# An attention and mixture-of-experts kernel: one PSUM bank moves from the max pass to the exponential pass

## The chip, the cores and the metric

The kernel runs on one core of one Trainium2 chip. The metric is device time in microseconds (us) of one execution, lower is better. TensorE (PE) multiplies, and writes its results to eight PSUM banks of 128 partitions x 512 float32. VectorE (DVE) and ScalarE (ACT) read them; GpSimd (POOL) works on SBUF, and SyncE (SP) issues most DMAs.

## The reference

```python
x = x + attn(layernorm(x))       # x: 4 x 512 x 128, 16 heads of 8
    # Q = (x Wdq) Wuq, K = (x Wdkv) Wuk, V = (x Wdkv) Wuv
    # softmax(causal(Q K^T / sqrt(8))) V, then Wo
x = x + ffn(layernorm(x))        # 8 experts of 128 x 128, the best 2 per token
    # gates = top-2 of softmax(x Wg + bg), normalised; sum of gate * (x We + be)
```

## The kernel before

There are B = 4 batch rows of S = 512 tokens, I = 8 blocks of 64. A row's 16 heads are worked off in two units of 8, so there are NU = 8 units. Each unit goes through two passes over the scores. The **max pass** computes the scores and reduces them to a maximum per query and head; the maxima are turned and go back by DMA as extra rows of the stacked Q. The **exponential pass** computes the scores again, transposed and already less the maximum, and takes exponentials (ScalarE), which are multiplied by V (the PV step).

A pass of a unit is NF = 24 **fills**. `FILLS` lists them: classes of c = 8 down to 1 key blocks, four fills in each of the classes 8 to 5, two in each of 4 to 1. A fill is one bank: two matmuls with the causal mask (64 or 128 wide) and two or four with Q and K (64 x c wide). `max_fill` writes a bank SM[F % NSM], and `maxima` (line 924) reduces it on VectorE, counting `s_smr`. `att_fill` writes the bank that `att_bank` names, and `exp` (line 769) reads it on ScalarE, counting `s_exp`. Line 518 is the mask and line 524 the product of `max_fill`; 551 and 557 are those of `att_fill`. `max_turn` (534) takes one more turn of the SM banks: it turns the maxima, `shift_high` (ACT, 760) and then `shift_low` (DVE, 931) read them.

The eight banks are three SM, two SA, PV (the sum of the PV step), and MA and MB for projections, transposes and experts.

The order on every engine is written out in loops over slots. The slot n of unit u + 1's max pass holds, on TensorE, `att_fill` of five fills earlier (LAG = 5, so of unit u or of the one before), then `max_fill(u + 1, n)`, then `pv` when a class has ended, then what the tables PREP, POST and MOE set in this slot: transposes (`xT` 465, `x2T` 613), projections (`up` 492), logits (619), experts (642, 648). VectorE has the reduction first and then its chores: layer norm (885 to 903), subtraction and cast of the projections (912, 915), router. Stage s below is the 24 slots in which max unit s is filled; stage 0 has no exponentials, and after stage 7 comes the last exponential unit alone. In the last unit the exponential fills rotate over four banks. The last batch row also uses the old SM and SA banks for its second half.

Of the kernel before, what the change touches and what calls it, by code (L numbers as in the profile page):

```python
# [38 lines left out]

LAG = 5  # L40
PV_BEHIND = 3
NSM = 3
WARM = (4, 3, 2, 1)


# [22 lines left out]
def build(nc, x, W_dq, W_uq, W_dkv, W_uk, W_uv, W_o, We, be, Wg, bg, out):  # L68
# [8 lines left out]
    NU = 2 * B  # L77
    SCALE = float(DK) ** -0.5
    FILLS = fill_plan(I, S)
    NF = len(FILLS)  # L80
# [5 lines left out]
    with ExitStack() as ctx:  # L86
# [3 lines left out]
        def pb(name):  # L90
            return ctx.enter_context(nc.psum_tensor(name, [P, 512], F32))

        def sem(name):
            return ctx.enter_context(nc.semaphore(name))
# [53 lines left out]


        SM = [pb(f"SM{n}") for n in range(NSM)]  # L150
        SA = [pb("SA0"), pb("SA1")]
        PV = pb("PV")
        MA = pb("MA")
        MB = pb("MB")
# [36 lines left out]
        s_exp = sem("exp_done")  # L191
# [65 lines left out]

        def att_bank(u, n):

            return SA[(NF * u + n) % 2] if u < NU - 1 else [SA[0], SA[1], SM[2], SM[1]][n % 4]  # L260

        def post_bank(b, part):

# [8 lines left out]
        def expert_bank(b, k):  # L272

            if b < B - 1:
                return (MA, MB)[k % 2]
            return [MA, MB, SM[2], SA[0], SA[1], PV, SM[0], SM[1]][k]

        def stacked(b):

# [176 lines left out]
        def _(pe):  # L456
# [49 lines left out]
            def max_fill(u, n):  # L506
                b, g, F = u // 2, u % 2, NMF * u + n
                if n == 0 and g == 0:
# [3 lines left out]
                    pe.wait_ge(s_pad[b], 64)  # L512
                if F >= NSM:
                    pe.wait_ge(s_smr, F - NSM + 1)
                c, rows, j0, m = FILLS[n]
                i, bank, k = c - 1, SM[F % NSM], slice(SUB * rows, SUB * rows + SUB)
                for s in range(2):
# [11 lines left out]
            def max_turn(u):  # L529
# [3 lines left out]
                for copy in range(2):  # L533
                    last = pe.matmul(SM[F % NSM][4 * I * copy:4 * I * (copy + 1), 0:P],
                                     MX[:, u % 2, :, :].rearrange("p j i -> p (j i)"), ident[:, :], start=True, stop=True)
                last.then_inc(s_smf, 1)

            def att_fill(u, n):
                b, g, F = u // 2, u % 2, NF * u + n
                if n == 0:  # L540
                    pe.wait_ge(s_sh[u % 2], 64 * (u // 2 + 1))
                if F >= 2 and (u < NU - 1 or n < 2):
                    pe.wait_ge(s_exp, F - 1)
                if u == NU - 1 and n == 2:
                    pe.wait_ge(s_smr, NMF * NU)
                if u == NU - 1 and n >= 4:
                    pe.wait_ge(s_exp, F - 3)
                c, rows, j0, m = FILLS[n]
                i, bank, k = I - c, att_bank(u, n), slice(SUB * rows, SUB * rows + SUB)
                for s in range(2):  # L550
                    pe.matmul(bank[SUB * s:SUB * s + SUB, 0:m * SUB * c].rearrange("p (j w) -> p j w", j=m)[:, :, 0:SUB],  # L551
                              identb[k, k], MSK[k, 1, :].unsqueeze(1).to_broadcast([SUB, m, SUB]),
                              start=True, stop=False, skip_group_check=True)
                for j in range(m):
                    for s in range(2):
                        h = 4 * s + 2 * g + j0 + j
                        last = pe.matmul(bank[SUB * s:SUB * s + SUB, SUB * c * j:SUB * c * (j + 1)],  # L557
                                         KS[k, b, h, SUB * i:SUB * i + SUB], QS[k, b, h, SUB * i:S],
                                         start=False, stop=True, skip_group_check=True)
                last.then_inc(s_saf, 1)  # L560
# [62 lines left out]
            def expert_biases(b, k):  # L623

                t, half = k // 2, k % 2
                n = T * b + t
                if b == 0 and k == 0:
                    pe.wait_ge(s_bin, 48)
                if b < B - 1 and t == 0:
                    if half == 0 and b + 2 < B:  # L630
                        pe.wait_ge(s_v, 2 * (b + 3))
                    if half == 1:
                        pe.wait_ge(s_lg, T * (b + 1))
                if n >= 1 and (b < B - 1 or t == 0):
                    pe.wait_ge(s_me[half], n)
                if b == B - 1 and k == 2:
                    pe.wait_ge(s_exp, NF * NU)
                    pe.wait_ge(s_ot, NU + 1)
                if b == B - 1 and k >= 6:
                    pe.wait_ge(s_lg, tiles(b, HALVES[k - 6]))  # L640
                cols = slice(4 * DO * half, 4 * DO * (half + 1))
                pe.matmul(expert_bank(b, k)[:, :], ON[:, 0:P], BEP[:, cols], start=True, stop=False)  # L642

            def experts(b, k):

                t, half = k // 2, k % 2
                cols = slice(4 * DO * half, 4 * DO * (half + 1))
                pe.matmul(expert_bank(b, k)[:, :], FT[:, b, t, :], WE[:, :, :].rearrange("p e n -> p (e n)")[:, cols],  # L648
                          start=False, stop=True).then_inc(s_mep[half], 1)
# [12 lines left out]
            for u in range(-1, NU + 1):  # L662
                for n in range(NF if u < NU else LAG):
                    now = NF * (u + 1) + n
                    a = NF * u + n - LAG
                    if a >= 0:
                        att_fill(a // NF, a % NF)
# [61 lines left out]
        def _(act):  # L729
# [25 lines left out]
            def shift_high(u):  # L755
                F = NMF * u + NF
                act.wait_ge(s_smf, F + 1)
                if u >= 2:
                    act.wait_ge(s_sh[u % 2], 64 * (u // 2))
                act.mul(SH[:, u % 2, :], SM[F % NSM][0:8 * I, 0:P], -1.0).then_inc(s_hi, 1)  # L760

            def exp(u, n):
                F = NF * u + n
                c, rows, j0, m = FILLS[n]
                i, q = I - c, 2 * rows + j0
                act.wait_ge(s_saf, F + 1)
                if I * u + i >= 2:
                    act.wait_ge(s_pv, I * u + i - 1)
                act.activation(PR[:, i % 2, q:q + m, 0:SUB * c],  # L769
                               att_bank(u, n)[:, 0:m * SUB * c].rearrange("p (j w) -> p j w", j=m),  # L770
                               ACT.Exp, scale=SCALE).then_inc(s_exp, 1)
# [26 lines left out]
            def weigh_hi(b, t, half):  # L798

                n = T * b + t  # L800
                act.wait_ge(s_mep[1], n + 1)
                act.wait_ge(s_g, tiles(b, WHOLE[0]) if b < B - 1 else tiles(b, HALVES[t // 2]))
                if n >= 2 and (b < B - 1 or t < 2):
                    act.wait_ge(s_o[n % 2], n // 2)
                for e in range(2 * half, 2 * half + 2):
                    last = act.activation(products(b, t)[:, 4 + e, :], expert_bank(b, 2 * t + 1)[:, e * DO:(e + 1) * DO], ACT.Copy,  # L806
                                          scale=G[:, b, t, 4 + e:5 + e])
                if half:
                    last.then_inc(s_me[1], 1)
# [333 lines left out]
```

## Time and profile before

| | us |
|---|---|
| median of 3 runs | 267.29 (266.12 to 268.49) |
| the profiled execution | 264.0 |
| its span, first to last instruction | 262.1 |

The profile's times are of the one profiled execution, in us from the start of its span. PE is TensorE's matmuls and PEld its weight loads, which run ahead of the matmuls. A row of the time line gives start and duration of one instruction or of several alike, merged, and in brackets how long its engine had been idle and what ended that.

### The profile page before, as it was taken

How to read it: one execution, taken by the hardware profiler on the slowest of the kernel's cores; microseconds unless marked ns; L12 is line 12 of the kernel's file. 1: busy time of each engine (PE TensorE's matmuls, PEld its weight loads, DVE VectorE, ACT ScalarE, POOL GpSimd, SP SyncE). 2: the span in 40 equal slices, each digit the busy share in tenths (PEclk: the TensorE clock that was granted, in tenths of full speed). 3: DMA queues.
4: the chain of work that ended last, by engine and by line, in shares of the span. 5: the costliest groups of instructions: out<-in, count | busy, mean ns of one | idle time of the engine just before them, and what ended most of it. 6: DMA issues, size and time to landing. Idle time of an engine off the chain costs nothing.

```text
span 262.1 us, 6930 instructions
## 1 busy us (share of the span) xinstructions
PE 205.0 (78%) x2737; PEld 93.1 (36%) x2737; DVE 170.8 (65%) x476; ACT 127.3 (49%) x317; POOL 68.1 (26%) x100
## 2 busy tenths in 40 slices
PE   3808787877787877899777887998798799986950
PEld 1402332333234434343333542333344433343510
DVE  4487965657877687587769675766668731104696
ACT  3310013565665575276565552577546527782150
POOL 7180101100102010048440010357101004751155
PEclk9985555979999999799999997999979959999995
DMA  4199802600000620000004400000000000000001
GB/s 115 35 241 245 179 16 63 177 6 6 3 0 18 174 58 1 6 11 14 13 11 118 129 3 3 4 14 19 15 0 3 3 5 11 12 22 1 0 10 30
DMA packets 16655, 11.74 MB, mean 45 GB/s; under 512 B 3664, under 2 KB 16432, under 8 KB 16624
## 3 DMA queue, kind: packets, MB, share of 16 engines
q1 hardware_dynamic: 16048, 10.49, 16.1%
q0 software_dynamic: 288, 0.79, 1.2%
q8 instruction: 21, 0.34, 0.5%
q14 instruction: 10, 0.08, 0.1%
q10 hardware_dynamic: 288, 0.03, 0.1%
HBM read 1.73 MB, written 1.05 MB: 11 GB/s over the span
## 4 chain that ended last, share of the span: by engine, by line
PE 50%; DVE 18%; ACT 13%; issue 8%; DMA 5%; POOL 3%; SPq 2%; ACTq 0%; DVEq 0%; POOLq 0%
PE PV L574 12%; ACT PR L769 9%; DVE MX L924 5%; PE SA L551 5%; PE SA L557 5%; PE MA L648 4%; PE MA L492 4%; PE MB L648 3%; DMA QS<-SH 2%; DMA QS<-PT 2%; PE MB L591 2%; DVE TOK L903 2%; PE MA L642 1%; PE SM L524 1%; PE SM L471 1%
## 5 line engine op out<-in xcount | busy, mean ns | idle before, releaser
L924 DVE TENSOR_REDUCE MX<-SM 128x1 f32<-128x512 f32 (+5 forms) x192 | 97.5, 551 | 33.5 <-PE SM L524 32.9
L769 ACT ACTIVATE PR<-SA 128x512 f32<-128x512 f32 (+4 forms) x180 | 82.6, 494 | 56.7 <-PE SA L557 55.1
L524 PE MATMUL SM<-KS,QS 64*64 64x64 bf16 (+7 forms) x512 | 63.2, 317 | 0.0
L574 PE MATMUL PV<-PR,VB 128*32 128x64 f32 (+7 forms) x512 | 45.8, 431 | 14.3 <-ACT PR L769 13.7
L557 PE MATMUL SA<-QS,KS 64*64 64x512 bf16 (+7 forms) x480 | 55.0, 296 | 0.0
L518 PE MATMUL SM<-MSK,identb 64*64 64x64 bf16 (+1 forms) x384 | 43.0, 228 | 9.9 <-DMA QS<-PT 7.1
L551 PE MATMUL SA<-MSK,identb 64*64 64x64 bf16 (+1 forms) x360 | 39.1, 220 | 8.2 <-ACT PR L769 5.8
L551 PEld LDWEIGHTS SA<-MSK,identb 64*64 64x64 bf16 x360 | 18.6, 107 | 61.3 <-ACT PR L769 43.0
L412 POOL TENSOR_TENSOR PROD<-PROD 128x512 f32<-128x512 f32 x13 | 16.6, 1278 | 65.5 <-ACT PROD L806 64.0
L395 POOL TENSOR_TENSOR RS<-VE,mhalf 128x4 f32<-128x4 f32 (+1 forms) x9 | 8.6, 951 | 82.9 <-DVE VE L893 82.9
L518 PEld LDWEIGHTS SM<-MSK,identb 64*64 64x64 bf16 x384 | 19.7, 109 | 19.3 <-DVE MX L924 10.5
L524 PEld LDWEIGHTS SM<-KS,QS 64*64 64x64 bf16 x512 | 26.4, 117 | 0.2 <-issue 0.2
L557 PEld LDWEIGHTS SA<-QS,KS 64*64 64x64 bf16 x480 | 23.6, 111 | 1.5 <-issue 0.4
L806 ACT ACTIVATE PROD<-MB,G 128x128 f32<-128x128 f32 x52 | 16.3, 372 | 7.6 <-PE MB L648 6.6
L574 PEld LDWEIGHTS PV<-PR,VB 128*32 128x32 f32 x512 | 10.3, 110 | 26.9 <-ACT PR L769 22.2
L1023 DVE TENSOR_TENSOR PROD<-MA,G 128x512 f32<-128x512 f32 x13 | 8.9, 686 | 13.5 <-PE MA L648 13.4
L648 PE MATMUL MA<-WE,FT 128*128 128x512 f32 x26 | 15.9, 700 | 0.0
L403 POOL TENSOR_TENSOR PT<-RES,PT 128x512 bf16<-128x512 f32 x6 | 6.9, 1155 | 30.5 <-DVE PT L915 30.5
L648 PE MATMUL MB<-WE,FT 128*128 128x512 f32 x26 | 13.3, 592 | 0.0
L735 ACT COPY FT<-MA 128x512 f32<-128x512 f32 x4 | 2.3, 583 | 20.7 <-PE MA L465 20.7
L903 DVE TENSOR_SCALAR TOK<-X,MV,RS 128x128 f32<-128x128 f32 x32 | 10.3, 376 | 2.5 <-POOL RS L395 2.4
L492 PE MATMUL MA<-FT,WF 128*128 128x512 f32 x14 | 9.7, 784 | 1.3 <-DVE RES L912 0.9
(149 smaller groups left out, 242.8 us busy)
## 6 DMA issues: line engine op xcount, KB each, us to landing
QS<-PT SPq DMA_DIRECT2D x24, 128.0 KB, 2.5
KS<-PT SPq DMA_DIRECT2D x18, 128.0 KB, 2.4
X<-in_L_attn_x_dram SPq DMA_DIRECT2D x4, 256.0 KB, 5.3
QS<-ZR SPq DMA_DIRECT2D x8, 128.0 KB, 3.5
KS<-ON SPq DMA_DIRECT2D x8, 128.0 KB, 3.5
out_dram<-TOK SPq DMA_DIRECT2D x16, 64.0 KB, 1.5
KS<-PT POOLq DMA_DIRECT2D x6, 128.0 KB, 4.2
WE<-in_L_ffn_We_dram SPq DMA_DIRECT2D x1, 512.0 KB, 6.2
```

Of the source, the lines that this page charges most:

```text
L412: pool.tensor_tensor(pr[:, 0:4, :], pr[:, 0:4, :], pr[:, 4:8, :], ALU.add).then_inc(s_sum[o], 1)
L492: pe.matmul(qk_bank(b, o)[:, :], WF[:, o, :], FT[:, b, :, :].rearrange("p t n -> p (t n)"), start=True, stop=True).then_inc(s_pp[o], 1)
L518: pe.matmul(bank[SUB * s:SUB * s + SUB, 0:m * SUB * c].rearrange("p (j w) -> p j w", j=m)[:, :, SUB * i:SUB * c], identb[k, k], MSK[k, 0, ...
L524: last = pe.matmul(bank[SUB * s:SUB * s + SUB, SUB * c * j:SUB * c * (j + 1)], QS[k, b, h, SUB * i:SUB * c], KS[k, b, h, 0:SUB * c], start ...
L551: pe.matmul(bank[SUB * s:SUB * s + SUB, 0:m * SUB * c].rearrange("p (j w) -> p j w", j=m)[:, :, 0:SUB], identb[k, k], MSK[k, 1, :].unsquee ...
L557: last = pe.matmul(bank[SUB * s:SUB * s + SUB, SUB * c * j:SUB * c * (j + 1)], KS[k, b, h, SUB * i:SUB * i + SUB], QS[k, b, h, SUB * i:S], ...
L574: last = pe.matmul(PV[32 * j:32 * j + 32, SUB * i:S], VB[:, b % 2, i, 4 * g + j, :], PR[:, i % 2, j, 0:S - SUB * i], start=(i == 0), stop= ...
L648: pe.matmul(expert_bank(b, k)[:, :], FT[:, b, t, :], WE[:, :, :].rearrange("p e n -> p (e n)")[:, cols], start=False, stop=True).then_inc( ...
L769: act.activation(PR[:, i % 2, q:q + m, 0:SUB * c], att_bank(u, n)[:, 0:m * SUB * c].rearrange("p (j w) -> p j w", j=m), ACT.Exp, scale=SCA ...
L806: last = act.activation(products(b, t)[:, 4 + e, :], expert_bank(b, 2 * t + 1)[:, e * DO:(e + 1) * DO], ACT.Copy, scale=G[:, b, t, 4 + e:5 ...
L903: dve.tensor_scalar(TOK[:, b, t, :], X[:, b, t, :], MV[:, k, b, t, 0:1], RS[:, k, b, t:t + 1], ALU.subtract, ALU.mult).then_inc(s_ln[k], 1)
L924: dve.tensor_reduce(MX[:, u % 2, q:q + m, c - 1], SM[F % NSM][:, 0:m * SUB * c].rearrange("p (j w) -> p j w", j=m), AX.X, ALU.max).then_in ...
```

## The change

NSM goes from 3 to 2 and a constant NSA = 3 replaces the two SA banks. `att_bank` rotates over three. `max_fill` is written with NSM and so waits for the reduction two before in place of three; `att_fill` waits for the exponential three before in place of two. In the last unit the third bank of four is SA[2] in place of SM[2], so that the wait for the end of all maxima stands at the fourth fill and not at the third.

```diff
-NSM = 3
+NSM = 2
+NSA = 3
...
-        SA = [pb("SA0"), pb("SA1")]
+        SA = [pb(f"SA{n}") for n in range(NSA)]
...
-            return SA[(NF * u + n) % 2] if u < NU - 1 else [SA[0], SA[1], SM[2], SM[1]][n % 4]
+            return SA[(NF * u + n) % NSA] if u < NU - 1 else [SA[0], SA[1], SA[2], SM[1]][n % 4]
...
-            return [MA, MB, SM[2], SA[0], SA[1], PV, SM[0], SM[1]][k]
+            return [MA, MB, SA[2], SA[0], SA[1], PV, SM[0], SM[1]][k]
...
-                if F >= 2 and (u < NU - 1 or n < 2):
-                    pe.wait_ge(s_exp, F - 1)
-                if u == NU - 1 and n == 2:
+                if F >= NSA and (u < NU - 1 or n < NSA):
+                    pe.wait_ge(s_exp, F - NSA + 1)
+                if u == NU - 1 and n == NSA:
                     pe.wait_ge(s_smr, NMF * NU)
```

No instruction is added or taken away, and the order on every engine stays; only waits move. Lines after the constants are one further down. On TensorE at the start of stage 0, the first three max fills before (SM are the max banks, QS and KS the stacked Q and K, MSK the mask; max_bank_read counts reductions):

```order
L518 MATMUL SM<-MSK,identb 64x64 [waits constants_made,pad_rows_in0,k_parts_of_row0_in,stacked_in0]
L518 MATMUL SM<-MSK,identb 64x64
L524 MATMUL SM<-KS,QS 64x512 x2
L518 MATMUL SM<-MSK,identb 64x64 x2
L524 MATMUL SM<-KS,QS 64x512 x2
L518 MATMUL SM<-MSK,identb 64x64 x2
L524 MATMUL SM<-KS,QS 64x512 x2
L518 MATMUL SM<-MSK,identb 64x64 [waits max_bank_read]
```

and now:

```order
L519 MATMUL SM<-MSK,identb 64x64 [waits constants_made,pad_rows_in0,k_parts_of_row0_in,stacked_in0]
L519 MATMUL SM<-MSK,identb 64x64
L525 MATMUL SM<-KS,QS 64x512 x2
L519 MATMUL SM<-MSK,identb 64x64 x2
L525 MATMUL SM<-KS,QS 64x512 x2
L519 MATMUL SM<-MSK,identb 64x64 [waits max_bank_read]
L519 MATMUL SM<-MSK,identb 64x64
L525 MATMUL SM<-KS,QS 64x512 x2
```

The third max fill waits for a reduction, where the fourth was the first to do so; every later one waits for a reduction one nearer. On TensorE in stage 1, the third exponential fill and the max fill ahead of it, before (SA are the exponential banks; exp_done counts exponentials):

```order
L551 MATMUL SA<-MSK,identb 64x64 x2
L557 MATMUL SA<-QS,KS 64x512 x2
L518 MATMUL SM<-MSK,identb 64x64 [waits max_bank_read]
L518 MATMUL SM<-MSK,identb 64x64
L524 MATMUL SM<-KS,QS 64x448 x2
L551 MATMUL SA<-MSK,identb 64x64 [waits exp_done]
L551 MATMUL SA<-MSK,identb 64x64
L557 MATMUL SA<-QS,KS 64x512 x2
```

and now:

```order
L552 MATMUL SA<-MSK,identb 64x64 x2
L558 MATMUL SA<-QS,KS 64x512 x2
L519 MATMUL SM<-MSK,identb 64x64 [waits max_bank_read]
L519 MATMUL SM<-MSK,identb 64x64
L525 MATMUL SM<-KS,QS 64x448 x2
L552 MATMUL SA<-MSK,identb 64x64 x2
L558 MATMUL SA<-QS,KS 64x512 x2
```

The third exponential fill waits for nothing; the fourth, behind it, is the first that waits.

## Rows read from the trace of the kernel before

**Rows 1.** Busy time by engine, whole span, from the page.
```profile
PE 205.0 (78%) x2737; PEld 93.1 (36%) x2737; DVE 170.8 (65%) x476; ACT 127.3 (49%) x317; POOL 68.1 (26%) x100
```

**Rows 2.** Waits, whole span: waiter <- releaser: us in total, times, longest.
```profile
ACT PR L769 <- PE SA L557: 55.1, 63, 3.6
PEld SA L551 <- ACT PR L769: 43.0, 78, 1.0
...
PE PV L574 <- ACT PR L769: 13.7, 25, 1.3
...
PEld SM L518 <- DVE MX L924: 10.5, 21, 1.5
...
PE SA L551 <- ACT PR L769: 5.8, 14, 0.5
```

**Rows 3.** The chain in order of time, start of stage 0: start, us, what.
```profile
21.08 0.02 issue
21.11 5.54 DVE MX L924 x10
```

**Rows 4.** Time line of ScalarE, two places in stages 1 and 2.
```profile
57.39 0.44 ACT L769 ACTIVATE PR<-SA 128x320 f32<-128x320 f32 x1 [0.18 <-PE SA L557]
...
69.20 1.97 ACT L769 ACTIVATE PR<-SA 128x448 f32<-128x448 f32 x4 [1.06 <-PE SA L557]
```

**Rows 5.** Stage 0: busy time and granted clock; time line of the first waiting fill.
```profile
20.35:36.30 15.95, 12.92 (x120) 5.77 (x120) 13.58 (x37) 0.59 (x1) 1.05 (x1) 0.50 0.81 168
...
21.11 0.69 DVE L924 TENSOR_REDUCE MX<-SM 128x1 f32<-128x512 f32 x1 [2.52 <-PE SM L524]
...
21.85 0.26 PE L518 MATMUL SM<-MSK,identb 64*64 64x64 bf16 x2 [0.30 <-DVE MX L924]
21.93 0.61 PE L524 MATMUL SM<-KS,QS 64*64 64x512 bf16 x2
```

**Rows 6.** Time line, turn between stages 0 and 1, VectorE and TensorE.
```profile
37.04 1.89 DVE L924 TENSOR_REDUCE MX<-SM 128x1 f32<-128x512 f32 x3
...
37.07 0.26 PE L518 MATMUL SM<-MSK,identb 64*64 64x64 bf16 x2
...
37.69 2.07 PE L492 MATMUL MA<-FT,WF 128*128 128x512 f32 x2
```

**Rows 7.** Time line, stage 1, then VectorE in stage 2.
```profile
46.09 0.22 PE L518 MATMUL SM<-MSK,identb 64*64 64x64 bf16 x2
...
46.57 1.06 PE L574 MATMUL PV<-PR,VB 128*32 128x512 f32 x8
...
46.62 0.62 DVE L924 TENSOR_REDUCE MX<-SM 128x1 f32<-128x448 f32 x1
...
71.62 1.09 DVE L924 TENSOR_REDUCE MX<-SM 128x1 f32<-128x320 f32 x2
```

**Rows 8.** Time line, stage 3, around the second layer norm's output.
```profile
95.78 0.48 DVE L924 TENSOR_REDUCE MX<-SM 128x1 f32<-128x320 f32 x1
...
96.58 0.48 DVE L924 TENSOR_REDUCE MX<-SM 128x1 f32<-128x320 f32 x1
97.06 1.12 DVE L903 TENSOR_SCALAR TOK<-X,MV,RS 128x128 f32<-128x128 f32 x4
...
98.10 0.68 DVE L924 TENSOR_REDUCE MX<-SM 128x2 f32<-128x512 f32 x1
...
98.24 0.24 PE L518 MATMUL SM<-MSK,identb 64*64 64x128 bf16 x2
```

**Rows 9.** Time line, stage 7, the same place.
```profile
203.29 0.24 PE L518 MATMUL SM<-MSK,identb 64*64 64x128 bf16 x2
...
203.49 0.69 DVE L924 TENSOR_REDUCE MX<-SM 128x2 f32<-128x512 f32 x1
```

**Rows 10.** The chain, expert matmuls in stage 4.
```profile
106.99 1.71 PE MA L648 x2
...
112.86 0.86 PE MA L648 x2
```

## The prediction

> **What bounds the kernel now.** I read the totals by engine first, then the waits, then the chain in order of time, then the time lines of the two engines that meet at each wait. The totals [rows 1] name TensorE: 205.0 of 262.1 us busy, VectorE 170.8, ScalarE 127.3. TensorE takes its queue in order, and whatever it waits for at the head of the queue delays everything behind. The waits [rows 2] show what that is. Its weight loads for exponential banks (SA) stood 43.0 us behind exponentials, 78 times; those for max banks (SM) stood only 10.5 us behind reductions, 21 times. Loads run ahead of matmuls, so this idle time counts too much. The matmul side is smaller: 5.8 us before SA fills, while PV multiplications, which want the finished exponential and no bank, waited 13.7 us. So the exponential banks as such cost TensorE's matmuls 5.8 us of idle time.
>
> The chain [rows 3] adds one place where that reading is wrong. In stage 0, the first max pass, ten reductions stand in it without a gap, 5.54 us. TensorE waits there without harm, because three banks keep VectorE fed. I call stage s the 24 slots in which max unit s is filled. Exponentials of unit s-1 run in the same slots, five behind.
>
> **What the change removes: the wait of an SA fill for the exponential two before.** It now wants the one three before. A gain needs ScalarE to have been idle because of it. Mostly it wasn't: a typical run of four exponentials takes 1.97 us without a gap while the fills of its banks wait [rows 4]. ScalarE's 55.1 us of waiting for SA fills [rows 2] lie around the PV multiplications, which stand ahead of those fills in TensorE's queue, and a bank doesn't change the queue. The gaps a bank does cause are like the 0.18 us at 57.39 [rows 4], where the fill could start only when the exponential two before had ended. Following each SA fill that started within 0.1 us of such an end, 16 of 27 left a gap, of 0.1 us on average and at most 0.23. Bounds: 0 (each given back at the next PV) to 1.6 us (16 x 0.1). I take 0.7, since about half of them are followed by a PV that waits for the same exponentials.
>
> The Trainium skill ("Perfetto Trace Analysis", Optimization Strategy) says that the same gap repeated over a stretch, on the engine that should be saturated, can mean too few PSUM buffers. By that rule the 78 waits are a shortage of exponential banks, which the change mends; the back-to-back exponentials speak against it. What it would give is rival two.
>
> **What it adds in stage 0.** An SM fill now waits for the reduction two before, not three. With two banks a bank's own cycle is fill, reduction, and the two hand-overs. At the half clock granted there (0.50 [rows 5]), a 512-wide fill takes from 21.85 to 21.93 + 0.61 = 22.54, 0.69 us; the first reduction started 0.03 us after its fill [rows 3, 5] and the fill of 21.85 0.05 us after the reduction before it, which began at 21.11 and took 0.69. The cycle is 0.69 + 0.03 + 0.69 + 0.05 = 1.46 us for two reductions, 0.73 each, against 0.60 now (start to start of 512-wide ones). The 448 and 384-wide ones come to 0.675 and 0.615 each against 0.53 and 0.46. Over the eight reductions that follow the first two: 2 x 0.13 + 4 x 0.145 + 2 x 0.155 = 1.15 us. The other twelve of the stage would lose 0.155 each, 1.9 us, but four chores of layer norm among them fill both banks meanwhile; carrying the slots one by one through those chores leaves 1.1. So the stage's turn comes 2.25 us later. Bounds 1.15 (chores hide all the rest) and 3.0 (they hide none).
>
> **Its turn.** The second fill of a stage, not the third, now waits for the turned maxima to be read, and the third for the first reduction. Before stage 1 that reduction ran 37.04 to 37.73; the third fill was at 37.07 and becomes 37.79, and the two f32 projection matmuls at 37.69 stand behind it [rows 6]: +0.7. The copy, the subtraction and the next projection hang on them, and attention begins with those, so nothing takes it up. At the later turns the same waits appear, but there the first exponential fill waited for the DMA of the shift rows or ScalarE was full, and I count 0.
>
> **One wait in stage 1.** The fill at 46.09 [rows 7] would wait for a reduction that begins at 46.62, after the subtraction and the cast of a projection, and takes 0.62: it goes at 47.30. The PV at 46.57 stands behind the fill, and the exponentials behind the PV: about 47.55, +1.0. Bounds 0.8 and 1.2. In stage 2 a fill due at 71.8 waits for the first of two reductions that start at 71.62 and are over 1.09 us later [rows 7], so for some 0.5 us from 71.62, to 72.15; the transposes of x behind it slip by 0.25. Small waits elsewhere add 0.2.
>
> **Stages 3, 5 and 7** have the second layer norm. The fill of slot 15 now wants the reduction that starts at 95.78 and lasts 0.48, so it goes at 96.3, and its own reduction, at 96.58 before, comes half a us behind it at 96.8: VectorE is 0.22 late. The four norm outputs (1.12 us) and the reduction at 98.10, 0.68 long, slip with it to 98.32 and 99.0 [rows 8]. The SM fill at 98.24 had its bank free with three; with two it needs that reduction and goes at 99.05, 0.83 later. The transposes of the normed rows stand behind it, and on them hang the logits, the gates and the stage's turn. +0.85 each in stages 3 and 5, which repeat. In stage 7 the same reduction starts at 203.49 (0.69) against a fill at 203.29 [rows 9]: 203.49 + 0.22 + 0.69 + 0.06 - 203.29 = 1.17, so +1.15. Bounds for the three: 1.4 (half, if logits have slack that I don't see) to 3.3. Stages 4 and 6 hold TensorE with expert matmuls, their reductions end in time: 0. The last unit has four banks as before: 0.
>
> **Sum.** 2.25 + 0.7 + 1.0 + 0.25 + 0.2 + 0.85 + 0.85 + 1.15 - 0.7 = +6.55 us. The profiled execution took 264.0 us, its span 262.1. It would become 270.6. It lies 3.3 us under the median of 267.29, and on the median the forecast is 267.3 + 6.6 = 273.9. A difference of under 1%, 2.7 us, can't be told from none in this kernel.
>
> **Rivals.** One: the pipeline takes up more than I see. TensorE's later delays are passed on only if no other wait ends later, and I followed each place alone. If all lower bounds hold (1.15 + 0.5 + 0.8 + 1.4) and the gain is 1.6, +2.3: 269.6, no change that can be measured. For it speaks that ScalarE and VectorE are idle half and a third of the span; against it that stage 0 is one chain of reductions.
>
> Two, faster: the third exponential bank lets exponentials run ahead through ScalarE's chores, and PV waits vanish. Its price: the 5.8 us before SA fills and half of 13.7 before PV [rows 2] come back, 12.6, against the 7.25 of costs: -5.4, 261.9. It decides from the point where exponentials had stood behind a fill without a bank more often than behind a PV; the rows 4 pattern says no.
>
> Three: the new waits let the clock fall more often. Two expert matmuls took 1.71 us at 106.99, soon after TensorE had idled, and 0.86 at 112.86 [rows 10], so a fall costs some 0.85 us there. Four or five more of them would give +10.5: 277.8. The Trainium skill ("TensorE: Matmul & The Clock Gate", HAM oscillation) says that waits between bursts of matmuls can send the engine back to half rate again and again; the trace's pair agrees as far as one fall goes. Stage 0 is at half rate anyway.
>
> **How the numbers follow.** Forecast (+4.5 to +8.5) 0.60; rival one 0.15, of which half still exceeds 1%; rival two 0.06, half of it inside 1%; rival three 0.19. The range takes in rival one's time and the nearer part of rival three: 269.6 to 277.6. Slower by over 1%: 0.60 + 0.19 + 0.07 = 0.86; within 1% 0.08 + 0.03 = 0.11; faster 0.03.
>
> **What would show it.** In the profile after: reductions in stage 0 with gaps, some 0.73 us apart at 512 wide; waits of SM loads for reductions of some 20 us in place of 10.5; SA loads' waits shorter, yet exponentials waiting for SA fills no less than 55.1; the first SA fill at about 46.2 in place of 43.23; the transposes after the layer norm in stage 3 0.8 us behind their place. If stage 0 ends no later, the fill's time was wrong; if PV waits fall by several us, rival two was right.

## The result and the profile after

The changed kernel takes 275.9 us (median of 10 runs, 271.53 to 277.21) against 265.54 of the kernel before (10 runs, 263.57 to 268.49). Run for run the ratio is **1.0306, with a 95% interval of 1.0237 to 1.0374**: 3% slower, 8.1 us on 265.54 (6.3 to 9.9 by the interval). It is below the ratio of the medians because it leaves out executions more than 1.5% above the fastest of their kernel, a slower state in which five of these ten fell. The profiled execution took 273.16 us with a span of 271.2, 9.1 us more than before.

The totals of the changed kernel, by engine, from its page:

```profile
PE 216.6 (80%) x2737; PEld 99.0 (37%) x2737; DVE 173.7 (64%) x476; ACT 126.7 (47%) x317; POOL 68.1 (25%) x100
```

Work is the same; TensorE's matmuls were busy 11.6 us longer [rows 1]. Some of it is the clock (in stage 3, 23.23 us at a granted clock of 0.88 against 19.27 at 1.00), some is there at full clock in both (in stage 5, 20.54 against 19.27), where a max fill and an exponential fill that used to start together now start one after the other in places (as at 107.00 and 107.45 below). The waits say more (waiter <- releaser: us, times, longest):

```profile
ACT PR L770 <- PE SA L558: 57.5, 62, 3.6
...
PEld SA L552 <- ACT PR L770: 30.8, 54, 0.8
PEld SM L519 <- DVE MX L925: 23.0, 47, 1.7
...
PE PV L575 <- ACT PR L770: 11.2, 16, 1.3
...
PE SM L519 <- DVE MX L925: 7.9, 20, 1.5
```

Against [rows 2], the loads for exponential banks wait 12 us less, those for max banks 12.5 us more. It looks like an even trade, and the reader should see why it isn't. ScalarE still stands 57.5 us for SA fills (55.1 before), so exponentials didn't come sooner, while the wait of an SM fill (7.9 us on the matmul side, 2.8 before) sits in front of all that TensorE has in its queue.

Where the 9.1 us came in is told by the turns of the maxima, which bound the stages. The windows of the changed kernel, to the first max fill, stage 0, to the first exponential fill, to the next turn, stages 2 to 5 and 7 (from and to; duration; busy time and count of PE, PEld, DVE, ACT, POOL; granted clock as a share of the full one; DMA; GB/s):

```profile
0.00:22.70 22.70, 10.64 (x57) 5.19 (x57) 11.40 (x24) 5.71 (x14) 11.74 (x30) 0.93 0.48 122
22.70:40.36 17.66, 13.75 (x116) 5.48 (x117) 14.56 (x37) 0.59 (x1) 1.05 (x1) 0.50 0.75 152
40.36:48.57 8.21, 7.23 (x29) 1.92 (x29) 4.61 (x8) 0.86 (x2) 1.15 (x1) 0.50 0.16 39
48.57:66.53 17.96, 14.25 (x248) 7.21 (x249) 10.34 (x21) 10.30 (x22) 1.16 (x1) 0.86 0.27 73
66.53:86.87 20.34, 17.77 (x305) 7.90 (x301) 15.76 (x40) 12.13 (x29) 2.16 (x2) 1.00 0.02 4
86.87:114.67 27.80, 23.23 (x361) 12.42 (x355) 20.19 (x67) 14.20 (x32) 2.17 (x2) 0.88 0.22 59
114.67:143.98 29.31, 27.09 (x325) 10.56 (x326) 20.53 (x47) 16.91 (x45) 13.89 (x18) 0.94 0.04 11
143.98:169.77 25.79, 20.54 (x360) 11.44 (x355) 20.07 (x67) 14.10 (x32) 2.17 (x2) 1.00 0.24 64
...
195.53:220.12 24.59, 19.63 (x328) 10.40 (x322) 18.91 (x65) 12.59 (x29) 1.02 (x1) 1.00 0.01 3
```

The same windows of the kernel before, those that the account below needs:

```profile
0.00:20.35 20.35, 8.21 (x57) 3.96 (x57) 11.36 (x24) 5.70 (x14) 11.75 (x30) 0.93 0.53 136
20.35:35.74 15.39, 12.36 (x117) 5.58 (x117) 13.58 (x37) 0.59 (x1) 1.05 (x1) 0.50 0.84 174
35.74:43.23 7.49, 6.55 (x29) 1.75 (x29) 4.42 (x8) 0.86 (x2) 1.15 (x1) 0.50 0.18 44
43.23:60.35 17.12, 13.32 (x247) 5.92 (x248) 10.10 (x21) 10.62 (x22) 1.16 (x1) 0.86 0.27 76
...
80.56:105.52 24.96, 19.27 (x361) 10.73 (x355) 19.71 (x67) 14.06 (x32) 2.17 (x2) 1.00 0.25 66
...
135.19:160.11 24.92, 19.27 (x360) 10.73 (x354) 19.70 (x67) 14.07 (x32) 2.17 (x2) 1.00 0.25 66
...
185.87:210.49 24.62, 20.26 (x328) 10.89 (x322) 18.74 (x65) 12.62 (x29) 1.02 (x1) 0.89 0.01 3
```

| | forecast | measured | |
|---|---|---|---|
| before the first max fill | 0 | +2.35 | same code, see below |
| stage 0 | +2.25 | +2.27 | both at half clock |
| to the first exponential fill | +0.7 | +0.72 | both at half clock |
| to the next turn | +1.0 | +0.84 | clock 0.86 in both; the exponential bank's gain is in it |
| stage 2 | +0.25 | +0.13 | |
| stage 3 | +0.85 | +2.84 | clock 0.88, was 1.00 |
| stage 4 | 0 | -0.36 | clock 0.94 in both; the gain is in it |
| stage 5 | +0.85 | +0.87 | both at full clock |
| stage 6 | 0 | 0 | |
| stage 7 | +1.15 | -0.03 | clock 1.00, was 0.89 |
| after its turn | 0 | -0.53 | 0.51 of it in the first 8 us, clock 0.78, was 0.71 |

The forecast had two more terms without a row here: 0.2 for small waits and -0.7 for the exponential bank. Where the clock is the same the rows meet it within 0.2 us, apart from stage 4. That is a statement on whole stages; in stage 1 and in stages 3 and 5 it hides terms of the wrong size, as the next sections show. Stages 3 and 7 mix the waits with the clock, and the runs below part them.

### The profile page after: what moved, and what is told of

The parts are those of the page before. It is cut to its first block, busy times and chain, and to the rows that moved or that the text cites. A ratio compares the mean times of both kernels' runs of the same rounds, so it can differ in the third digit from the quotient of the medians.

```text
span 271.2 us, 6930 instructions
## 1 busy us (share of the span) xinstructions
PE 216.6 (80%) x2737; PEld 99.0 (37%) x2737; DVE 173.7 (64%) x476; ACT 126.7 (47%) x317; POOL 68.1 (25%) x100
## 4 chain that ended last, share of the span: by engine, by line
PE 52%; DVE 23%; ACT 8%; issue 7%; DMA 3%; POOL 3%; SPq 2%; DVEq 0%; ACTq 0%; POOLq 0%
PE PV L575 11%; DVE MX L925 8%; PE SA L558 4%; PE SA L552 4%; ACT PR L770 4%; PE SM L525 4%; PE MA L649 4%; PE MA L493 4%; PE SM L519 3%; PE MB L649 3%; DVE TOK L904 3%; DMA QS<-PT 2%; PE MB L592 2%; DVE ST L886 2%; PE SM L472 2%
## 5 line engine op out<-in xcount | busy, mean ns | idle before, releaser
L925 DVE TENSOR_REDUCE MX<-SM 128x1 f32<-128x512 f32 (+5 forms) x192 | 100.4, 553 | 37.6 <-PE SM L525 35.6
L770 ACT ACTIVATE PR<-SA 128x512 f32<-128x512 f32 (+4 forms) x186 | 84.4, 494 | 59.3 <-PE SA L558 57.5
L525 PE MATMUL SM<-KS,QS 64*64 64x64 bf16 (+7 forms) x512 | 66.1, 318 | 0.0
L558 PE MATMUL SA<-QS,KS 64*64 64x512 bf16 (+7 forms) x496 | 55.9, 299 | 0.0
L575 PE MATMUL PV<-PR,VB 128*32 128x64 f32 (+7 forms) x512 | 45.8, 430 | 11.7 <-ACT PR L770 11.2
L552 PEld LDWEIGHTS SA<-MSK,identb 64*64 64x64 bf16 x372 | 19.3, 108 | 49.9 <-ACT PR L770 30.8
L558 PEld LDWEIGHTS SA<-QS,KS 64*64 64x64 bf16 x496 | 24.4, 111 | 3.3 <-issue 0.6
L913 DVE TENSOR_TENSOR RES<-MA,PT 128x512 f32<-128x512 f32 x7 | 4.8, 692 | 11.5 <-ACT PT L744 11.5
```

The source lines that it names most:

```text
L575: last = pe.matmul(PV[32 * j:32 * j + 32, SUB * i:S], VB[:, b % 2, i, 4 * g + j, :], PR[:, i % 2, j, 0:S - SUB * i], start=(i == 0), stop= ...
L770: act.activation(PR[:, i % 2, q:q + m, 0:SUB * c], att_bank(u, n)[:, 0:m * SUB * c].rearrange("p (j w) -> p j w", j=m), ACT.Exp, scale=SCA ...
L925: dve.tensor_reduce(MX[:, u % 2, q:q + m, c - 1], SM[F % NSM][:, 0:m * SUB * c].rearrange("p (j w) -> p j w", j=m), AX.X, ALU.max).then_in ...
```

## The places themselves

Stage 0 is where the reader can see the cycle of two banks. VectorE's and TensorE's rows at its start, in the changed kernel:

```profile
23.43 1.29 DVE L925 TENSOR_REDUCE MX<-SM 128x1 f32<-128x512 f32 x2 [2.63 <-PE SM L525]
24.91 2.65 DVE L925 TENSOR_REDUCE MX<-SM 128x1 f32<-128x512 f32 x4 [0.18 <-PE SM L525]
...
24.18 0.26 PE L519 MATMUL SM<-MSK,identb 64*64 64x64 bf16 x2 [0.77 <-DVE MX L925]
24.25 0.62 PE L525 MATMUL SM<-KS,QS 64*64 64x512 bf16 x2
```

The third fill goes at 24.18, when the first reduction is over, ends at 24.87, and the third reduction starts at 24.91. First to third is 24.91 - 23.43 = 1.48 us, where the forecast had 1.46, and VectorE, which ran ten reductions without a gap before [rows 3], stands 0.18 us before the third. The first ten reductions take 6.72 us here (23.43 to 30.15) against 5.54, so 1.18 of the stage's 2.27 us come in them, where the forecast had 1.15, and the rest comes among the chores.

In stage 1 the wait that stands ahead of a PV (TensorE, then VectorE):

```profile
52.64 0.22 PE L519 MATMUL SM<-MSK,identb 64*64 64x64 bf16 x2 [1.46 <-DVE MX L925]
...
52.95 1.37 PE L575 MATMUL PV<-PR,VB 128*32 128x512 f32 x8
...
51.62 0.43 DVE L916 CAST PT<-RES 128x512 bf16<-128x512 f32 x1
51.97 1.65 DVE L925 TENSOR_REDUCE MX<-SM 128x1 f32<-128x448 f32 x3
```

The fill answers to the one at 46.09 in [rows 7]: it stood 1.46 us, until the reduction behind the cast was over. In [rows 7] it went at once, and the PV half a us later.

In stage 3 the fill behind the layer norm's outputs:

```profile
105.69 1.11 DVE L904 TENSOR_SCALAR TOK<-X,MV,RS 128x128 f32<-128x128 f32 x4
106.71 1.28 DVE L925 TENSOR_REDUCE MX<-SM 128x2 f32<-128x512 f32 x2
...
107.00 0.22 PE L552 MATMUL SA<-MSK,identb 64*64 64x64 bf16 x2
...
107.45 0.24 PE L519 MATMUL SM<-MSK,identb 64*64 64x128 bf16 x2
```

The exponential fill of the slot goes at 107.00, the max fill, which went 0.02 us behind it in [rows 8] (98.24, its SA fill at 98.22), goes 0.45 us behind it, and the transposes of the normed rows follow at 107.79. Against the slots 14 of the two kernels (8.56 us apart) it is 0.65 us late, where the forecast had 0.83: the outputs before it slipped by 0.07 only, not by 0.22.

That is less than the 0.87 us that the stage loses at full clock. The rest comes at the turn, where the forecast had counted nothing for the later stages. Stage 5 shows it best, as it has the full clock in both kernels: its second max fill and that of slot 14, before (turn at 135.19) and then in the changed kernel (turn at 143.98):

```profile
135.76 0.19 PE L518 MATMUL SM<-MSK,identb 64*64 64x64 bf16 x2
...
150.15 0.22 PE L518 MATMUL SM<-MSK,identb 64*64 64x64 bf16 x2
```

```profile
145.88 0.22 PE L519 MATMUL SM<-MSK,identb 64*64 64x64 bf16 x2 [0.96 <-DVE SH L932]
...
159.22 0.22 PE L519 MATMUL SM<-MSK,identb 64*64 64x64 bf16 x2
```

The second fill wants the bank of the turned maxima, and the read of them (`shift_low`, L932) comes behind a subtraction and a cast on VectorE. The fill goes 1.33 us later after its turn than before (1.90 against 0.57), and 0.28 of that is still there at slot 14 (15.24 against 14.96), ahead of the layer norm. Slot 18 of this stage is 0.93 late (18.61 against 17.68) and the turn behind it 0.87. So of the stage's loss some 0.28 us come from its own turn and some 0.6 from the norm outputs.

## Experiments

All runs come with runs of the kernel before on the same chip, which is what each ratio compares with. The stage lengths are read from each profile as above, from turn to turn.

**The max bank's cost alone.**

```diff
-NSA = 3
+NSA = 2
...
```

The third exponential bank stays declared and lies idle until the last unit, whose waits are kept as they were.

> The changed kernel with two exponential banks in place of three (the eighth bank lies idle until the last unit): the cost of the max bank alone. Theory one (the loss is all of the max banks, and the third exponential bank gives back some 0.7 us): 0.7 us (0 to 1.6) above the changed kernel, some 7 us above the kernel before, and stage 0 (first max fill to first turn) 17.7 us long as in the changed kernel, 15.4 before. Rival (the third exponential bank gives several us, hidden by a larger loss of the max banks): 4 us or more above the changed kernel, with more idle time of ScalarE in stages 1 to 7.

Ratio 1.0336 (1.0259 to 1.0412) to the kernel before, median 273.69 us; the intervals of this kernel and of the changed one overlap, so the third exponential bank's worth is too small to be told from the times. Stage 0 took 17.67 us. The profile shows the bank's worth where the clock agrees: in the stretch from the first exponential fill to the second turn, and in stage 4:

```profile
48.58:67.04 18.46, 14.00 (x247) 6.49 (x248) 10.27 (x21) 10.51 (x22) 1.15 (x1) 0.88 0.26 70
114.72:144.34 29.62, 26.63 (x322) 10.57 (x326) 20.32 (x47) 17.00 (x45) 13.86 (x18) 0.94 0.04 11
```

18.46 against 17.96 and 29.62 against 29.31: 0.5 and 0.3 us; in stage 3, at full clock, 25.87 against 25.83 of the next run. Some 1 us in all, not several. Against the kernel before, 18.46 (clock 0.88) is 1.34 us above 17.12 (clock 0.86): that is the cost of the waits in stage 1 without the gain, where 1.0 was forecast and 1.2 was the bound.

TensorE's waits say the same of the bank. Here its matmuls waited 4.9 us for exponentials before SA fills (5.8 before, in no row of the changed kernel) and 11.7 before PV (13.7 and 11.2). So the third bank did away with the waits of SA fills, and the waits of PV fell by 2.0 us without it.

**Three max banks in stage 0 only**, with the third exponential bank as the third, and then the turned maxima in another bank too. In both, the third exponential fill first waits for all reductions of stage 0.

```diff
+        def max_bank(F):
+            return [SM[0], SM[1], SA[2]][F % 3] if F < NMF else SM[F % NSM]
...
# the second kernel: MB for F == NF, and the first two fills of stage 1 wait for the reductions alone
+            return MB if F == NF else [SM[0], SM[1], SA[2]][F % 3] if F < NF else SM[F % NSM]
```

> The changed kernel, but the first unit's max pass, when no exponentials run, takes the third exponential bank as its third bank. Theory one: stage 0 is 15.4 us long again in place of 17.7, and the whole 2.3 us faster than the changed kernel; the turn behind it still costs 0.7 us (from the turn to the first exponential fill 8.2 us in place of 7.5 before). Rival one (later waits take it up): stage 0 shorter, the whole within 0.5 us of the changed kernel. Rival three (the clock decides): the time follows the number and length of the half-clock stretches, not this edit.

> As the one before, and the turned maxima of the first unit go to the bank MB, idle then, so that the second fill of stage 1 doesn't wait for them. Theory one: from the first turn to the first exponential fill 7.5 us in place of 8.2, the whole 3.0 us faster than the changed kernel, 4 to 5 us above the kernel before. If the two projection matmuls wait for something else too, the 0.7 us stay.

Stage 0 took 15.39 us in both, to the hundredth that of the kernel before. But the times are 274.0 us with a ratio of 1.0313 (1.0196 to 1.0431), and 273.26 with 1.0272 (1.0179 to 1.0365): the 2.3 us can't be seen in them, and the intervals are wide enough to hold them or not (2.3 us are 0.9%). The profiled execution of the first took 276.67 us, the longest of its five. Its windows show what lay over the gain in that one (stage 0, from the first exponential fill to the next turn, stages 2 and 3):

```profile
23.07:38.46 15.39, 12.37 (x116) 5.59 (x116) 13.57 (x37) 0.58 (x1) 1.04 (x1) 0.50 0.82 171
...
46.67:66.53 19.86, 16.93 (x247) 8.12 (x248) 10.33 (x21) 10.22 (x22) 1.15 (x1) 0.67 0.24 66
66.53:89.33 22.80, 21.44 (x304) 9.51 (x300) 15.94 (x40) 12.50 (x29) 2.16 (x2) 0.74 0.01 3
...
89.34:115.17 25.83, 20.55 (x361) 11.46 (x355) 20.06 (x67) 14.10 (x32) 2.17 (x2) 1.00 0.24 64
```

The granted clock was 0.67 and 0.74 in the two stretches behind, where the changed kernel had 0.86 and 1.00, and they are 1.9 and 2.5 us longer, more than the gain. What the other executions did, no profile shows. Its stage 3 at full clock is 25.83, 0.87 above 24.96: that is what stage 3 loses without the clock.

The second of the two missed its expectation: with the turned maxima out of the way, the turn to the first exponential fill still took 8.21 us. The time line of TensorE there:

```profile
38.81 0.27 PE L525 MATMUL SM<-MSK,identb 64*64 64x64 bf16 x4
...
40.29 0.26 PE L525 MATMUL SM<-MSK,identb 64*64 64x64 bf16 x2 [0.78 <-DVE MX L933]
```

Two fills go at once, as before, and the third waits for the first reduction. So the 0.7 us hang on that wait, as the prediction had it, and the read of the turned maxima costs nothing by itself at this turn.

**Three max banks in stages 0 to 2**, with MB, which is idle until stage 3.

```diff
+            return [SM[0], SM[1], MB][F % 3] if F < 3 * NMF else SM[F % NSM]
```

> The changed kernel, with MB, which is idle until the first row's second half begins, as a third max bank in stages 0 to 2. My account of the run before (turned maxima in MB) was wrong: with two max banks it is the third fill of a stage, which waits for the first reduction, that holds the projection matmuls by 0.7 us, and it still had two banks there. Theory one now: stage 0 15.4 us, turn to first exponential fill 7.5, then 17.1 or less to the next turn and 20.2 for stage 2, as before; stages 3 and 5 stay at 0.85 and stage 7 at 0.5 to 1.1 us above the kernel before at the same clock; the whole 3.9 us faster than the changed kernel, 3 above the kernel before. If the loss lay in the late stages, less than 1 us faster than the changed kernel.

Stage 0 took 15.39 us, the turn to the first exponential fill 7.48, and to the next turn 16.99 at a clock of 0.77:

```profile
37.94:45.42 7.48, 6.54 (x28) 1.75 (x28) 4.42 (x8) 0.86 (x2) 1.15 (x1) 0.50 0.18 43
45.42:62.41 16.99, 13.60 (x247) 6.47 (x248) 9.81 (x21) 10.09 (x22) 1.16 (x1) 0.77 0.28 76
```

The ratio is 1.0124 (0.9982 to 1.0266), median 271.9 us, fastest run 267.08 against 271.53 of the changed kernel's fastest: 4.5 us, where 3.9 were expected. The two were timed on different chips and the interval is wide, so the total only leans that way. What is shown are the lengths: stage 0 and the turn are those of the kernel before, and the stretch behind is no longer than before at a lower clock (16.99 at 0.77, 17.12 at 0.86). Together with stage 1 these are 3.8 us of the changed kernel's loss, over half. Stage 2 can't be compared, 21.44 us at 0.84 against 20.21 at 1.00, and stage 3 kept its loss, 25.82 at 0.96.

**The third exponential bank on top of three max banks**, in stages 1 and 2, with MB.

```diff
+            if u < 2:
+                return [SA[0], SA[1], MB][(NF * u + n) % 3]
```

> The kernel before, with MB as a third exponential bank for the first two units: what the third exponential bank gives with the three max banks kept. Theory one: 0.2 to 0.6 us in stages 1 and 2 together (at the gaps of ScalarE where a fill waited for the exponential two before), so no difference that can be timed. Rival two (the exponential bank is worth several us, the max bank eats it): 1.5 us or more in these two stages alone.

```profile
43.24:60.02 16.78, 13.19 (x247) 6.79 (x248) 9.71 (x21) 10.30 (x22) 1.16 (x1) 0.87 0.28 77
60.02:79.91 19.89, 15.64 (x304) 7.14 (x300) 15.42 (x40) 12.12 (x29) 2.16 (x2) 1.00 0.02 4
```

16.78 and 19.89 us against 17.12 and 20.21: 0.34 and 0.32, in the upper part of what was expected. TensorE's waits for PV didn't fall with this bank, 15.8 us against 13.7; those before SA fills fell from 5.8 to 3.5. The time is 264.45 us (11 runs) against 267.15, a ratio of 0.9946 (0.9903 to 0.9989). This is the lowest ratio of all kernels here, but half a percent is less than the prediction held to be tellable, and twice what the two stages give.

**The norm outputs parted**, to test the place in stages 3, 5 and 7.

```diff
-ln2_out=15, ln2_out2=15,
+ln2_out=15, ln2_out2=16,
```

> The changed kernel, with the last two of the four norm outputs of the second layer norm one slot later on VectorE (rows 0 to 2), so that one more reduction stands ahead of them. Theory one says that stages 3, 5 and 7 lose 0.6 to 0.9 us each because a max fill waits for the reduction behind all four outputs: that reduction comes 0.56 us earlier now, and the transposes wait for the last outputs instead, so 0.3 to 0.4 us less in stages 3, 5 and 7 each, and nothing elsewhere; about 1 us in all, too little to time. If the loss there came from something else (the projections or the clock), the stages keep their length.

```profile
88.91:114.39 25.48, 20.56 (x360) 11.51 (x355) 20.07 (x67) 14.10 (x32) 2.17 (x2) 1.00 0.24 65
...
194.81:219.08 24.27, 19.67 (x328) 10.48 (x323) 18.93 (x65) 12.58 (x29) 1.02 (x1) 1.00 0.01 3
```

Stages 3 and 7 are shown; stage 5 took 25.46 us. All at full clock: 25.48 against 25.83, 25.46 against 25.79, 24.27 against 24.59, 0.32 to 0.35 us less in each, as expected. Stages 2, 4 and 6 differ by the clock and by less than 0.1 us where it is the same. So the reduction behind the outputs is one thing that the fills wait for; some 0.5 us of each stage's loss stay, among them the 0.28 from the turn. Ratio 1.0241 (1.0174 to 1.0308).

**One max bank.** `SM[0]` for all fills, and each fill waits for the reduction just before (one execution).

> The changed kernel with one max bank only (the other lies idle until the end): the suspected cost doubled. Theory one: a bank's cycle of fill, reduction and two hand-overs, 1.46 us for a 512-wide fill at half clock, is now the distance of every two reductions, so stage 0 is about twice as long, 20 x 1.35 + some 4 us = 30 to 32 us against 17.7. In the later stages every max fill stands in TensorE's queue until the reduction just before it is over, some 0.5 us in half of 168 slots: 60 us and more above the changed kernel in all. If the loss with two banks came from the clock and not from the cycle, the distances of the reductions in stage 0 would stay under 1.2 us.

```profile
23.36 0.69 DVE L925 TENSOR_REDUCE MX<-SM 128x1 f32<-128x512 f32 x1 [0.78 <-PE SM L525]
24.84 0.69 DVE L925 TENSOR_REDUCE MX<-SM 128x1 f32<-128x512 f32 x1 [0.78 <-PE SM L525]
```

The distance is 1.48 us, the whole cycle of a bank, and stage 0 takes 30.6 us. The time, 384.15 us, is 110 us above the changed kernel, where 60 or more were expected. In its one profile, stages 2 to 7 came to 238 us against 154, at a granted clock of 0.58 and 0.71 over long stretches, which my estimate of the waits alone had left out.

**Does the half clock make two banks too few?** Zero-operand matmuls keep TensorE busy, 24 of them in the DMA wait before stage 0; then one per slot of stage 0 as well; then 34 and one per slot.

```diff
             values(0)
+            for _ in range(24):
+                pe.matmul(SM[0][:, :], identb[:, :], ZR[:, :], start=True, stop=True)
...
                         max_fill(u + 1, n)
+                    if u == -1:
+                        pe.matmul(PV[:, :], identb[:, :], ZR[:, :], start=True, stop=True)
```

> The kernel before, with 24 matmuls of a zero operand on TensorE ahead of stage 0, while the stacked rows are still on their way (13 to 20 us), to keep the clock up. Nothing is left out of the result. Theory: reductions bound stage 0 anyway, so it stays near 15 us (the transposes and the fills about its end gain 0.7), and the two projection matmuls of 2.07 us behind it take 1.1 each: 2 to 3 us faster than the kernel before. If the clock falls all the same, no difference, or slower by what the matmuls stick out.

> The changed kernel with the same 24 matmuls. Theory one says that two max banks bind in stage 0 because a fill at half clock takes 0.69 us: at the full clock it takes 0.48, the cycle of a bank 1.25 us for two 512-wide reductions, 0.62 each against 0.60, so stage 0 comes to 15 us in place of 17.7 and the gap to the kernel before there goes from 2.3 to under 0.6 us. The whole 4 to 5 us faster than the changed kernel. If the clock is not what makes the cycle bind, stage 0 stays above 17 us.

The 24 held the clock up to stage 0 only. In stage 0 it was 0.50 and 0.51, which lasted 15.4 us in the kernel before and 17.5 in the changed one, so neither of the gains expected came and the question stayed open. Ratios 1.0003 (0.9947 to 1.006) and 1.0292 (1.0191 to 1.0392).

> The kernel before with the 24 matmuls ahead of stage 0 and one more matmul of a zero operand (128x512, into the bank PV, idle then) after each max fill of stage 0. Nothing is left out. The 24 alone did not hold the clock: it fell to half at 20.5 us, when stage 0 began, and rose at 51.2. If one more matmul per slot holds it: stage 0 stays at some 15 us, since reductions bound it, the turn to the first exponential fill falls from 7.5 to about 5.3, and the half-clock time of 23 us in these two goes: 2 to 4 us faster than the kernel before. If it falls all the same: stage 0 longer, up to 20 us, since a 0.43 us matmul joins each 0.6 us slot.

> The changed kernel with the same matmuls. If they hold the clock, this tells whether two max banks bind in stage 0 only because of the half clock, as theory one says: stage 0 at most 16 us in place of 17.7, and the gap to the kernel before with the same matmuls under 0.8 us there in place of 2.3. If the gap stays at 2 us with the clock held, the cycle binds for another reason. If the clock isn't held, stage 0 comes to 18 to 21 us and the question stays open.

> The changed kernel with one zero-operand matmul per slot of stage 0 as before, and 34 in place of 24 of them ahead of it, so that TensorE doesn't idle for the 2.4 us before stage 0, after which the clock fell in the run with 24. For the question whether two max banks bind in stage 0 at the full clock too. With the clock held through stage 0, theory one says at most 16.8 us there, within 0.8 us of the 16.2 of the kernel before with such matmuls and the clock held; a gap of 2 us would refute it. If the clock falls again, stage 0 is above 20 us and the question stays open.

One more matmul per slot holds the clock in some executions and not in others. The profiled execution of the kernel before with them, 265.79 us, held it (mean clock 0.937); its other four took 277.29 to 280.2 us at 0.867 to 0.879, so there is no ratio. The changed kernel with 24 didn't hold it and took 26.3 us for stage 0 at 0.51, where 18 to 21 were expected (median 280.06 us). With 34 it did. Stage 0, first of the kernel before with 24:

```profile
22.81:39.02 16.21, 16.00 (x141) 6.49 (x141) 14.52 (x37) 0.59 (x1) 1.05 (x1) 1.00 0.91 169
```

and of the changed kernel with 34:

```profile
22.62:39.69 17.07, 16.17 (x142) 6.47 (x141) 14.94 (x37) 0.59 (x1) 1.04 (x1) 1.00 0.74 159
```

At full clock the gap in stage 0 is 0.86 us in place of 2.27 (0.8 was the bound expected), and from the turn to the first exponential fill it is 0.73 as at half clock (5.83 against 5.10). The first ten reductions take 6.53 us there with three banks and 6.52 with two; most of the gap arises in the five behind the layer norm's statistics (2.71 us against 2.14). One reservation: the extra matmul paces both kernels (0.65 us per reduction in the first ten, 0.55 before; fills of the changed kernel some 0.6 apart in those five), so the runs don't show two banks at full clock without it. This last kernel had a ratio of 1.0104 (0.9985 to 1.0224) and a median of 270.58 us, and no other form with the bank moved in all stages came so near the kernel before, though the interval is wide.

## Why the prediction was right

**What bounds the kernel**: TensorE's in-order queue, not the longest column of waits. The two sums of load waits traded 12 us for 12.5, and the kernel lost 8. The signs named beforehand came: SM loads waited 23.0 us (some 20), exponentials 57.5 for SA fills (no less than 55.1), and the first SA fill went at 48.57, which is 46.22 without the 2.35 us lost before stage 0 (46.2).

**The gain of the third exponential bank**, 0.7 us (0 to 1.6): 0.5 and 0.3 in two stretches with two max banks, 0.34 and 0.32 in two with three. About 1 us. Rival two is refuted, though much of its 12.6 us of waits did go: the 5.8 before SA fills left the table and those before PV fell by 2.5. The fall before PV is no sign for it, since it came with two exponential banks too (11.7 us) and not with three beside three max banks (15.8). And while these waits fell in the changed kernel, those of the matmuls of SM fills rose from 2.8 to 7.9 us. The reading by the Trainium skill ("Perfetto Trace Analysis", Optimization Strategy) of repeated gaps as too few PSUM buffers was tried on the exponential banks; these runs give it some 1 us there.

**Stage 0**, 2.25 us: 2.27 in the trace, in both of its parts, and all of it gone when the third bank came back for that stage alone. **The turn**, 0.7: 0.72, and it went when the third fill had its bank (7.48 us). My expectation for the run with the turned maxima elsewhere forgot that third fill, which the prediction had named.

**Stage 1**, 1.0: too small. The fill waited 1.46 us where 1.2 were read, and without the exponential bank's gain the stretch lost 1.34; with 0.5 of gain in it, 0.84. **Stages 3 and 5**, 0.85 each: 0.87 and 0.87 at full clock, but by luck in part. At the norm outputs the loss is some 0.6, as the outputs slipped by 0.07 and not by 0.22, and 0.28 come from the wait for the turned maxima at the stage's own turn, a wait that the prediction named and counted as 0. No run takes these two apart beyond what the norm outputs parted gave, 0.35. **Stage 7**, 1.15: the term is too large. From slot 10 of the stage to slot 22, where the clock is full in both kernels, the changed one takes 11.69 us against 10.77, 0.92 more. **Stage 4**, 0: it gained 0.36, the exponential bank's share there.

**Rival one**, that the pipeline takes the costs up, is refuted by the same stages: 2.27, 0.72, 1.34 and 2.66 (0.87 + 0.87 + 0.92) all lie above its 1.15, 0.5, 0.8 and 1.4.

**The clock** is what the sum had left to rival three. From the first max fill on, the profiled execution lost 6.8 us, close to the 6.55 of the sum; adding the stages at equal clock (2.27 + 0.72 + 0.84 + 0.13 + 0.87 - 0.36 + 0.87 + 0.92) gives 6.3. The remaining 2.3 us of the span came before the first max fill, in code that the change doesn't touch. The ratio says 8.1, some 1.8 us more than the stages at equal clock, but its interval begins at 6.3, so the stages alone could be all of it. The runs of the changed kernel had mean clocks of 0.871 to 0.895, those of the kernel before, in the experiments, 0.874 to 0.906, so a part of rival three may be in the result. The traces don't tie it to the new waits: in stage 3 the clock fell in the changed kernel's profile (0.88) and stayed up in those with two exponential banks, with three max banks in stage 0 and with the norm outputs parted (1.00 each), which have the same waits there or nearly so.

## What to carry to other kernels

Judge the number of buffers from the cycle of one buffer (fill, hand-over, read, hand-over) against the reader's own time for as many items: with n buffers the cycle is divided by n, and the spare buffer is what keeps the reader fed when the writer is at half clock or the reader has chores in between. A column of waits shows which loads stood, not what stood behind them: an SA wait here covered time in which ScalarE was busy anyway, an SM wait blocked the queue. In a kernel whose clock moves, compare stages with equal granted clock and keep the total for the verdict. And when a stage comes out as forecast, follow its slots: in stage 5 two terms of the wrong size added up to the right one.

## What I had not expected

The stretch before the first max fill took 20.35 to 23.07 us in kernels whose code is the same there. In the changed kernel's profile the transposes of x took longer than in that before; TensorE's rows, changed kernel first:

```profile
9.39 1.06 PE L466 MATMUL MA<-ident,TOK 128*128 128x128 f32 x4
```

```profile
8.36 0.60 PE L465 MATMUL MA<-ident,TOK 128*128 128x128 f32 x4
```

They took 1.06 against 0.60 us, and a zero-operand matmul of 128x512 next to them 0.63 against 0.38. Such matmuls took 0.61 us in the run whose stage 0 had a granted clock of 0.51 and 0.39 where it was 1.00, so TensorE looks to be at half clock here in the one and not in the other, though the profile gives 1.00 for both. The change isn't the cause that these runs point to: forms of the changed kernel began stage 0 as early as 20.6 and 21.3 us, and a form of the kernel before at 22.81. After the first exponential fill the clock rose 1.4 us later in the kernel before, and 13.9 us later in the kernel with the turned maxima moved. Whole runs move too: the kernel before itself ran from 263.26 to 269.77 us over the study, its fastest runs at a mean clock of 0.905 and its slowest at 0.881.
